# More spare TensorE products in a language-model tower: at the top of a sequence, ahead of the shared experts' gate, and in two pauses of the last sequence

## The edit

Spare products are issued at five more places: three before the first transposes of `attn_tensor` and one behind each of its four tiles; in `ssm_tensor`, in the first three sequences two at the end; in the last sequence four before the output product's wait and seven at the end. Each is a float32 product of a 128x128 weight with 512 columns into a bank (2, 0 or 3) that holds nothing at that moment, and nothing reads it.

```diff
@@ attn_tensor
 
+            spare_products(2, 3)
             for t in range(NT):
                 pe.wait_ge(S["u0_ready"], t + 1)
...
                 last.then_inc(S["t0_ps"], 1)
+                spare_products(2, 1)
             for lv in range(1, LEVELS):
@@ ssm_tensor
                 long_fir(pe, 0, 32, 64)
+            if not ahead:
+                spare_products(0, 4)
             pe.wait_ge(S["y_ready"], DI // P)
...
             if ahead:
                 for n in range(6):
                     unit_turn_tensor(pe, n)
+                spare_products(3, 2)
+            else:
+                spare_products(3, 7)
```

## The computation

```python
h = tok(x, emb0..3, proj1..3)
h = h + attn(layernorm(h), ...)      # q,k,v; T = inverse of (I + M) per chunk; delta rule; FIRs; gate; o_w
h = h + peer(layernorm(h), ...)      # top-16 of 4096 product keys, up and down tables
# L1_attn
xz = x @ W_in.T + b_in; x_proj, z = split(xz); x_proj = silu(x_proj)
b = x_proj @ W_B.T                   # 16 states
hs = scan(0.9 * h + 0.1 * b_t)
y = (hs @ W_C.T + D * x_proj) * silu(z)
h = h + y @ W_out.T + b_out
# L1_ffn, x = layernorm(h)
weights = softmax(x @ gW + gb)       # 15 experts, top 3
h = h + shared_experts(x) + sum_e gated_e * expert_e(x) + x
```

## Baseline

| | |
|---|---|
| time, median of 3 (lowest, highest) | 2412.5 us (2406.59, 2415.83) |
| profiled execution: time, span | 2413.77 us, 2412.0 us |
| TensorE matmul busy | 1976.4 us, 82% |
| VectorE busy | 1735.9 us, 72% |
| ScalarE busy | 574.0 us, 24% |
| GpSimd busy | 409.9 us, 17% |
| mean granted TensorE clock | 0.879 of full |

### Profiler output for the unedited kernel

How to read it: one execution, slowest core, us unless ns; L and a number is a source line. 1 busy time by engine, 2 the same in 40 slices (tenths; PEclk the granted TensorE clock), 3 DMA queues, 4 the chain that set the end, 5 groups by cost and what they waited for, 6 DMA issues and landing times. The chain is left out here.

```text
span 2412.0 us, 36626 instructions
## 1 busy us (share of the span) xinstructions
PE 1976.4 (82%) x13080; PEld 1446.1 (60%) x13080; DVE 1735.9 (72%) x5838; ACT 574.0 (24%) x1027; POOL 409.9 (17%) x336
## 2 busy tenths in 40 slices
PE   5799991899998927999989369889993497699996
PEld 3686441776783416857944158569441484488885
DVE  2797799988766999977769999867589983222221
ACT  2342230022242310122424100324331002122221
POOL 2042000001550000005500000045000000334443
PEclk9688995898999967989999769899996597799998
DMA  8401011022010101221001010510010100278886
GB/s 198 68 1 21 14 48 70 2 71 49 23 22 4 58 11 62 45 61 36 10 12 49 14 71 2 105 36 2 9 44 18 71 2 35 63 204 215 218 215 151
DMA packets 158662, 145.25 MB, mean 60 GB/s; under 512 B 102510, under 2 KB 133842, under 8 KB 156386
## 3 DMA queue, kind: packets, MB, share of 16 engines
q1 hardware_dynamic: 114658, 74.11, 11.8%
q10 hardware_dynamic: 26752, 49.89, 6.6%
q0 software_dynamic: 17088, 19.10, 4.6%
HBM read 120.71 MB, written 24.46 MB: 60 GB/s over the span
## 5 line engine op out<-in xcount | busy, mean ns | idle before, releaser
L2052 POOL DMA_INDIRECT rows_d<-xn,slot_u x48 | 47.5, 990 | 1526.3 <-DVE slot_u L2018 1512.8
L1696 PE MATMUL bank<-arena 128*128 128x256 f32 x1024 | 251.2, 395 | 0.0
L1670 PE MATMUL bank<-xT,arena 128*128 128x512 f32 x512 | 225.7, 593 | 2.3 <-ACT arena L643 2.3
L1711 PE MATMUL bank<-arena 128*128 128x32 f16 x4096 | 157.4, 192 | 68.4 <-DVE arena L1586 68.4
L1696 PEld LDWEIGHTS bank<-arena 128*128 128x128 f32 x1024 | 192.5, 195 | 23.2
L1711 PEld LDWEIGHTS bank<-arena 128*128 128x128 f16 x4096 | 152.9, 118 | 87.2 <-DVE arena L1586 62.5
L2203 DVE TENSOR_SCALAR arena<-bank,arena 128x256 f32<-128x256 f32 x76 | 37.8, 539 | 217.3 <-PE bank L2145 217.3
L873 DVE SCALAR_TENSOR_TENSOR arena<-arena,long_w 128x512 f32<-128x512 f32 x248 | 175.2, 767 | 0.2
L1670 PEld LDWEIGHTS bank<-xT,arena 128*128 128x128 f32 x512 | 96.8, 190 | 121.4 <-issue 113.6
L1414 POOL TENSOR_TENSOR arena<-arena,level_mask 128x512 f32<-128x512 f32 x96 | 129.8, 1362 | 212.0 <-DVE arena L1225 140.7
L1679 PE MATMUL bank<-ident,arena 128*128 128x128 f32 x48 | 12.3, 428 | 185.7 <-DVE arena L1554 106.3
(11 more groups left out here) (364 smaller groups left out, 3843.5 us busy)
## 6 DMA issues: line engine op xcount, KB each, us to landing
arena<-in_W ACTq DMA_DIRECT2D x76, 512.0 KB, 4.2
arena<-in_fir_long SPq DMA_DIRECT2D x8, 2048.0 KB, 12.1
arena<-in_downT SPq DMA_DIRECT2D x64, 256.0 KB, 2.7
arena<-in_up SPq DMA_DIRECT2D x16, 1024.0 KB, 8.9
arena<-rows_d ACTq DMA_DIRECT2D x38, 256.0 KB, 3.8
arena<-in_W SPq DMA_DIRECT2D x8, 1024.0 KB, 8.6
rows_d<-arena SPq DMA_DIRECT2D x15, 256.0 KB, 4.2
arena<-in_wq SPq DMA_DIRECT2D x1, 2048.0 KB, 9.5
```

What stands on the lines that cost most here:

```text
L1670: last = nc.tensor.matmul(B[n % 2][:, :], tab_d[:, (n // 2) % 2, n % 2, k, :], xT[:, k, :], start=(k == 0), stop=(k == KD - 1))
L1696: last = nc.tensor.matmul(B[6 + t % 2][:, 0:D], grid[:, j, t * P:(t + 1) * P], tab_u[:, j, :], start=(j == 0), stop=(j == XC - 1))
L1711: last = nc.tensor.matmul(B[n % 4][:, t * YC:(t + 1) * YC], hx[:, t // SIDE, :, t % SIDE], hw[:, i, t // SIDE, :, t % SIDE], start=(i == 0 ...
```

## On the chip

The kernel needs nearly the same time, 0.25% less.

The kernel took 2408.8 us (median of 19 runs, 2404.38 to 2411.67), beside 2414.28 us for the kernel before in as many runs; the ratio is 0.9975, 95% interval 0.9966 to 0.9983. It is faster by 0.25%, some 4 to 8 us, less than half of the 13 us that were forecast; the time lies inside the stated range.

What follows compares the result with a forecast made beforehand. TensorE was taken to set the pace at the places touched, its clock halving after short pauses. Gains of 9 + 4.5 + 2.5 = 16 us, less 3 for other engines, gave 13 us: 2399.5 us, range 2388 to 2411.

Steps and rivals of the forecast that it cites:

- The top of a sequence: Before and behind the first transposes: spares hold the clock, some 3 us less in each of three sequences, together -9.
- the three groups of products behind the 16: Top of a sequence, three later groups of TensorE products: 0.8 us less each with the clock kept.
- The delay: Top of a sequence: the added spares hold the work up by about 1 us, taken off the gain.
- In the first sequence nothing was counted: Top of the first sequence: clock already low, spares cost 1.76 us each, gain counted as 0.
- The gate of the three ahead sequences: Two spares cover a 1.5 us wait before the gate; 3 us to win, at half credit -4 to -5 in all.
- the case that the clock falls anyway: Ahead gates: the moving operand has only 15 columns, so the clock may fall despite the spares; hence half credit.
- the first pause: Last sequence, before the output product: four spares cost up to 7 us against 3.37 us idle, repaid by faster output products: 0.
- 2.5 us at the gate: Last sequence: seven spares delay transposes 2 us; transposes, gate, shared products gain 5.5, part lost waiting for routing choice: -2.5.
- What other engines hold back: Whole kernel: 3 us taken off the summed gain of 16 us for what engines other than TensorE hold back.

## Looking back

### Why the prediction was right in direction and more than twice too large

The main cause of the measured outcome, 2408.8 us against 2414.28: the spare products keep TensorE's clock up at the top of a sequence and at the last sequence's gate, but that pays only in the last of the four sequences (1.9 us at its top, 2.4 us from its output product to the first routed product, 4.3 us of a traced span that shrank by 4.9). At the top of the second and third sequence VectorE was the next limit; at the gates of the first three the low clock only stood somewhere else. The stretches are from one trace of each kernel.

**The top of a sequence, forecast 3 us in each of three sequences, 9 in all.** The mechanism was read rightly: the 16 products behind the first transposes went from 3.75 to 2.02 us, and they take 2.02 us at every top of every kernel that has these spares. The failed step is that the second and third sequence were taken to be like the fourth, whose rows I had read. In those two VectorE works on the next sequence's token numbers for 9 us behind its last tile, and at full clock TensorE waits 2.41 us for it; from the store to the first attention product these sequences went from 68.03 to 68.22 us. With that work moved to the end of the inverse in two sequences, and all spares kept, the stretch was 65.80 us and the kernel took 2402.65 us (ratio to before 0.9956, 0.9938 to 0.9974); 4.8 us of what it gained over the change come from these two stretches. With the same move and no new spares it was 67.71 and 66.88 us (0.9988, 0.9974 to 1.0003). The size was off too, in the last sequence 1.9 us and not 3. The term that was too large is that of the three groups of products behind the 16, counted at 0.8 us each: they gave 0.8, 0.4 and 0 us. In the kernel before, the low clock ended within them, as TensorE's timeline there shows (1.06 us is the group of 8 at full clock):

```profile
1632.34 1.92 PE L1130 MATMUL bank<-arena 128*128 128x128 f32 x8
1634.04 1.45 PE L969 MATMUL bank<-arena 128*128 128x128 f32 x8
```

The delay was counted at 1 us: the spares start only when the engines are released for the new sequence, after 1.71 us, which puts the first transposes 1.1 us later and the 16 products 0.6 us. In the first sequence nothing was counted, and the first attention product starts at the same 196.2 us.

**The gate of the three ahead sequences, forecast 4 to 5 us, got 0.** The step that failed is that a filled wait in front of the gate takes the low stretch away. The gate's products shrank from 3.60 to 1.96 us, 1.6 us. But in the first sequence the clock fell at 585 us instead of 580 and stayed low for as long, now over the shared products, which lost 1.7 us, and the other two sequences were the same. The prediction had named the case that the clock falls anyway and gave it half credit; it was the whole case. Nor is it shown that these spares moved the low stretch: with the spares at the top alone and none here, the gate's products took 1.96 us as well. Three more spares in front of the gate, or between its products, hold the clock over the gate (16.2 us from output product to ranks instead of 16.85), but with the three in front a low stretch stood in the second layer of all three sequences and cost 3.3 us each: ratio to before 0.9997 (0.9981 to 1.0013). The same 3.3 us stand in one sequence of two kernels that have no spares at the gates. Low clock stood in another place, it was not removed; what decides its place stays open.

**The last sequence, forecast 0 at the first pause and 2.5 us at the gate.** The first pause gave nothing (0.1 us), as said: spares of 5.87 us, output product 2.4 us shorter. The gate gave 3.1 us up to the ranks, and 2.4 us up to the first routed product, because a short low stretch falls later, into the first products of the second layer (0.59 of full clock from 2070 to 2074 us). The 13.3 us to the ranks are the same in all five kernels that have these seven spares, and 14.3 to 16.6 us in the three that have not. With this part alone the trace shows the same 13.34 us to the ranks as the whole change; its total, 0.9996 (0.9986 to 1.0006), can't be told from none.

**What other engines hold back, forecast 3 us.** It was larger: 4.8 us at the top of two sequences, by the kernel with the spares and the token numbers late.

**What I left out.** In both traces a low stretch falls into the output projection of the attention in every sequence (3.4 to 3.7 us for a group that takes 1.99 us at full clock). Where it falls is worth 1.5 us: over the first half it hides behind VectorE, over the second it is paid in full. TensorE's timeline of the projection in the last sequence, kernel before and then kernel after:

```profile
1742.32 1.99 PE L1112 MATMUL bank<-o_w,arena 128*128 128x256 f32 x8 [0.68 <-ACT arena L1217]
...
1747.11 3.44 PE L1112 MATMUL bank<-o_w,arena 128*128 128x256 f32 x8 [0.68 <-ACT arena L1217]
```

```profile
1742.09 3.68 PE L1114 MATMUL bank<-o_w,arena 128*128 128x256 f32 x8 [0.68 <-ACT arena L1219]
...
1746.89 1.99 PE L1114 MATMUL bank<-o_w,arena 128*128 128x256 f32 x8 [0.67 <-ACT arena L1219]
```

In these two traces it gave 1.4 us in the last sequence and took 1.6 us in the first (3.61 and 1.99 us there before, 1.99 and 3.68 after), so it cancels in the spans. Such shifts may be what the repeated runs scatter by, 2406.27 to 2423.57 us for the kernel before; that is not shown, but with the last sequence's spares alone, where the first sequence has the same instructions as before, the trace has its store at 635.5 us instead of 630.5.

The Trainium skill, page "TensorE: Matmul & The Clock Gate", section "HAM oscillation — how this bites in real kernels", describes a kernel in which every wait between two groups of products is followed by a group at the low clock. At the top of a sequence the trace agrees: behind a wait of 3.26 us the granted clock was 0.53 from 634 to 645 us before, and 1.00 from 634 to 647 us after the wait was filled. At the ahead gates it does not decide the matter, as the products behind an open wait of 1.5 us ran at full clock in one kernel and at half clock in another.

### What to carry to other kernels

Before paying for a higher clock in a stage, read the same stage in every round of the loop, and ask which engine would be next: here three of four rounds had VectorE work of 9 us in parallel with the slow products. Neither the top's spares alone (ratio 0.9994) nor moving that work alone (0.9988) gave anything clear, while the move on top of the whole change took the ratio from 0.9975 to 0.9956. Follow the granted clock beyond the stretch that was repaired, as the low stretch can stand on denser work afterwards and nothing is won. And compare durations of the same stretch between traces: at the top of a sequence, in the kernels with the spares there, they repeated to some 0.02 us from kernel to kernel, while the total scattered by 0.7%. That holds only where the low clock falls at the same place; at the ahead gates the same instructions took 15.24 to 18.13 us, so one trace does not settle what a change there is worth.

### What the runs showed of the hardware

VectorE's tiny instructions (128x4 elements) took 0.15 to 0.17 us, but in the second sequence of the changed kernel 7 of 17 took 1.18 to 1.25 us while GpSimd ran a row of elementwise products of 1.23 us each (seven in 8.62 us, 638.78 to 647.40); from 647.42 on they were short again. Moved to 690.75 and later, behind GpSimd's last one of these (it ended at 686.3), all 17 took 0.15 to 0.17 us. VectorE's timeline in the kernel with the spares and the token numbers late, second sequence:

```profile
691.02 0.16 DVE L557 TENSOR_SCALAR id_ge<-ids_f 128x4 f32<-128x4 f32 x1
691.09 0.17 DVE L556 TENSOR_SCALAR id_low<-ids_f 128x4 f32<-128x4 f32 x1
```

So most of the 9 us in VectorE's way go with GpSimd's work beside them. The Trainium skill, page "SBUF — State Buffer", section "SBUF: two separate sides", says that GpSimd and VectorE share one pair of ports, which VectorE needs in its two-port modes or when it reads two inputs from SBUF, and that the pair is an exclusive lock for a whole instruction. The trace agrees in that the long ones last as long as a GpSimd product (1.25 against 1.23 us); which mode each of them ran in is not shown. No run here took GpSimd's products away to prove it.

In the kernel before, the clock also fell while TensorE was issuing without a break, in eight products with 16 of 128 rows of weights: 0.74 in the window from 2025 to 2030 us, and 4.75 us for the eight, before the 3.37 us pause began. This too depends on more than the products: with three more spares in front of the ahead gates the same eight took 3.69 us, at full clock.
